# Window attention: values per eight columns of keys, shared by neighbouring blocks

## The diff under test

A block's 14 columns of keys are now cut into its first eight columns (112 keys) and the other six (84 keys), instead of twice seven (98 and 98). Each group of eight columns of the row has its values made once, into one of four slots of a single tile. A block multiplies with its own group and the next one, and of the next one only the first six columns meet probabilities that are not zero. So a block makes one new group, the first block of a row two. ScalarE's copy of the values is 128 columns wide, 256 in the first block of a row. The rows of the PSUM banks of the turned probabilities that are not written are set to zero at the start. The turned input strips are written to PSUM in another order (every fourth element) so that ScalarE reads and writes them with four neighbouring elements innermost.

```diff
-KHALF = NKEY // 2
+KEYS_A = BS * WIN
+KEYS_B = NKEY - KEYS_A
...
-        value = [sb(f"value{i}", [128, 2, C]) for i in range(2)]
+        value = sb("value", [128, 4, C])
...
-            for buf in xwin + kwin + probT + value:
+            for buf in xwin + kwin + probT + [value, *probT_ps]:
...
-                            dve.tensor_copy(probT[m % 2][0:KHALF, 2:4].rearrange("k p h q -> k (p h q)"), probT_ps[1][0:KHALF, :]
+                            dve.tensor_copy(probT[m % 2][0:KEYS_A, 2:4].rearrange("k p h q -> k (p h q)"), probT_ps[1][0:KEYS_A, :]
...
-                if j < 2:
-                    src = src.rearrange("c (r w) -> c r w", r=ROWS)
-                elif j < 4:
+                if j < 4:
                     src = src.rearrange("c (w r) -> c w r", r=ROWS)
...
-                    keep_strip(done, j, xwin[slot][:, HALO:HALO + W, rows].rearrange("c w r -> c r w"))
+                    keep_strip(done, j, xwin[slot][:, HALO:HALO + W, rows])
...
-                            act.activation(probT[m % 2][0:KHALF, 0:2].rearrange("k p h q -> k (p h q)"), probT_ps[0][0:KHALF, :], ACT.Copy
+                            act.activation(probT[m % 2][0:KEYS_A, 0:2].rearrange("k p h q -> k (p h q)"), probT_ps[0][0:KEYS_A, :], ACT.Copy
...
-                            act.activation(value[m % 2][0:KHALF].rearrange("k h c -> k (h c)"), value_ps[0:KHALF, :], ACT.Copy
-                                           ).then_inc(value_kept, 1)
+                            vc = m % NBC
+                            first, n_new = ((0, 2) if vc == 0 else ((vc + 1) % 4, 1))
+                            keys = KEYS_B if vc == NBC - 1 else KEYS_A
+                            act.activation(value[0:keys, first:first + n_new].rearrange("k h c -> k (h c)"), value_ps[0:keys, 0:C * n_new],
+                                           ACT.Copy).then_inc(value_kept, 1)
...
-                    for k in range(2):
+                    for k, keys in enumerate((KEYS_A, KEYS_B)):
                         at = 256 * (p % 2) + 128 * k
-                        last = pe.transpose(probT_ps[half][0:KHALF, at:at + 128], prob[m % 4][:, p, KHALF * k:KHALF * k + KHALF], ident[:])
+                        last = pe.transpose(probT_ps[half][0:keys, at:at + 128], prob[m % 4][:, p, KEYS_A * k:KEYS_A * k + keys], ident[:])
...
-                        last = pe.transpose(strip_ps[:, W * r:W * r + W], xhat[:, ROWS * j + r, :], ident[:])
+                        last = pe.transpose(strip_ps[:, r:ROWS * W:ROWS], xhat[:, ROWS * j + r, :], ident[:])
...
-                            for k in range(2):
-                                last = pe.matmul(value_ps[0:KHALF, C * k:C * k + C],
-                                                 xwin[v % SLOTS][:, BS * vc + WIN // 2 * k:BS * vc + WIN // 2 * (k + 1), :].rearrange("c k r -> c (k r)"),
+                            for k, col in enumerate((0, 1) if vc == 0 else (vc + 1,)):
+                                cols = min(BS, PADW - BS * col)
+                                last = pe.matmul(value_ps[0:cols * WIN, C * k:C * k + C],
+                                                 xwin[v % SLOTS][:, BS * col:BS * col + cols, :].rearrange("c k r -> c (k r)"),
...
-                                                     value[m % 2][:, k, 32 * p:32 * p + 32], probT[m % 2][:, p, k, :], start=(k == 0),
+                                                     value[:, (m % NBC + k) % 4, 32 * p:32 * p + 32], probT[m % 2][:, p, k, :], start=(k == 0),
```

## What the kernel has to compute

```python
BS, HS, NH = (8, 3, 8)
WIN = BS + 2 * HS            # 14
DQK = 16
DV = 16
q = x @ q_w.T                # (B, NH, blocks, 64, DQK) after the reshape
kv = x @ kv_w.T
kv = jnp.pad(kv, ((0, 0), (HS, HS), (HS, HS), (0, 0)))
ri = (np.arange(nhb) * BS)[:, None] + np.arange(WIN)[None, :]
ci = (np.arange(nwb) * BS)[:, None] + np.arange(WIN)[None, :]
kvw = kv[:, ri]
kvw = kvw[:, :, :, ci]       # every block's own 14 x 14 window
...
attn = jnp.einsum('bhnqd,bhnkd->bhnqk', q * SCALE, k) + bias
attn = jnp.where(valid, attn, -jnp.finfo(attn.dtype).max)
attn = jax.nn.softmax(attn, axis=-1)
out = jnp.einsum('bhnqk,bhnkd->bhnqd', attn, v)
...
return out @ proj_w.T + proj_b
```

## Baseline

| what | value |
|---|---|
| time, median of three runs | 9682.26 us |
| time of the profiled execution | 9646.93 us |
| its span | 9645.2 us |
| TensorE matmul busy in the span | 7623.2 us (79%) |
| VectorE busy | 6363.2 us (66%) |
| ScalarE busy | 4891.8 us (51%) |
| from 5100 to 8700 us (3600 us): TensorE, VectorE, ScalarE, GpSimd busy | 3244.61, 2269.53, 2803.24, 2066.45 us |
| mean granted TensorE clock there, as a share of full speed | 0.94 |

### Its profile

The page is one execution under the profiler, slowest core; times in us unless marked ns, Lnnn a source line. Parts: engine busy times, 40 slices in busy tenths (PEclk is TensorE's granted clock), DMA queues, the critical chain, the costliest instruction groups (busy, mean ns, idle before and its releaser), DMA issues. The chain is left out here.

```text
span 9645.2 us, 369222 instructions
## 1 busy us (share of the span) xinstructions
PE 7623.2 (79%) x141914; PEld 5789.9 (60%) x141914; DVE 6363.2 (66%) x22160; ACT 4891.8 (51%) x15052; POOL 2840.0 (29%) x2469
## 2 busy tenths in 40 slices
PE   6777777777777776639398989999898979896658
PEld 5666666666666664229266656666566656663248
DVE  7777777777767777980366656666566656667951
ACT  3333334333333333320187867877687868784310
POOL 0000000000000001220265655555565646563221
PEclk9889889888989897555599989999899989996555
DMA  2333323333333332233011111111111111112232
GB/s 73 82 79 79 86 76 85 79 78 86 78 82 80 79 85 77 81 83 105 20 28 29 28 28 27 25 32 26 28 31 27 30 31 28 29 29 58 81 92 74
DMA packets 1115468, 562.47 MB, mean 58 GB/s; under 512 B 455664, under 2 KB 1077812, under 8 KB 1113840
## 3 DMA queue, kind: packets, MB, share of 16 engines
q1 hardware_dynamic: 1109744, 535.27, 21.8%
q0 software_dynamic: 4096, 4.17, 0.2%
HBM read 375.83 MB, written 162.33 MB: 56 GB/s over the span
## 5 line engine op out<-in xcount | busy, mean ns | idle before, releaser
L1330 POOL TENSOR_TENSOR c_prob<-c_prob,c_inv 128x784 f32<-128x784 f32 x1024 | 1528.3, 1492 | 1493.5 <-DVE c_inv L1445 1493.5
L1527 ACT ACTIVATE c_prob<-c_score,c_low 128x196 f32<-128x196 f32 x4096 | 1815.6, 454 | 89.4 <-DVE c_low L1385 89.4
L430 ACT ACTIVATE c_V<-c_v_ps 128x512 f32<-128x512 f32 x1224 | 732.4, 598 | 2039.7 <-PE c_v_ps L517 2034.5
L517 PE MATMUL c_v_ps<-c_wv,c_xT 128*32 128x128 f32 x39168 | 1474.5, 292 | 110.8 <-issue 109.9
L517 PEld LDWEIGHTS c_v_ps<-c_wv,c_xT 128*32 128x32 f32 x39168 | 1197.4, 118 | 377.7 <-issue 262.7
L223 DVE TENSOR_TENSOR c_band<-c_A,c_mask 128x2016 f32<-128x2016 f32 x612 | 1349.4, 2252 | 0.0
L1567 PE MATMUL c_probT_ps<-c_ident,c_prob 128*98 128x128 f32 x8192 | 1137.5, 283 | 0.0
L537 PE MATMUL c_acc_ps<-c_band,c_V 128*32 128x60 f32 x34816 | 759.6, 229 | 412.2 <-DVE c_band L223 360.0
L1567 PEld LDWEIGHTS c_probT_ps<-c_ident,c_prob 128*98 128x98 f32 x8192 | 873.5, 130 | 239.4 <-issue 211.0
L537 PEld LDWEIGHTS c_acc_ps<-c_band,c_V 128*32 128x32 f32 x34816 | 655.8, 118 | 501.7 <-DVE c_band L223 264.8
L1445 DVE RECIPROCAL c_inv<-c_total 128x4 f32<-128x4 f32 x1024 | 179.7, 176 | 1160.6 <-ACT c_prob L1527 630.7
(11 more groups left out here) (203 smaller groups left out, 12448.1 us busy)
## 6 DMA issues: line engine op xcount, KB each, us to landing
att_hbm<-c_att SPq DMA_DIRECT2D x136, 648.0 KB
c_A<-att_hbm SPq DMA_DIRECT2D x1088, 72.0 KB, 2.3
c_xs<-x SPq DMA_DIRECT2D x72, 512.0 KB, 4.5
c_xin<-xp SPq DMA_DIRECT2D x69, 512.0 KB, 5.6
c_xres<-xp SPq DMA_DIRECT2D x68, 512.0 KB
x<-c_xout SPq DMA_DIRECT2D x68, 512.0 KB
f_xg<-x SPq DMA_DIRECT2D x68, 512.0 KB, 4.2
f_xg<-out SPq DMA_DIRECT2D x68, 512.0 KB, 4.1
```

The source lines that it names most:

```text
L430: act.activation(dst.rearrange("p j c -> p (j c)"), v_ps[f % 2][:], ACT.Copy).then_inc(v_kept, 1)
L517: last = pe.matmul(v_ps[f % 2][32 * p:32 * p + 32, C * t:C * t + C], xT[u][di][:, 4 * j + dj:4 * j + dj + 4, :].rearrange("c w r -> c (w r ...
L1330: pool.tensor_tensor(prob[m % 4][:], prob[m % 4][:], bcast(inv[m % 4][:], 2, NKEY), ALU.mult).then_inc(prob_ready, 1)
L1527: last = act.activation(prob[m % 4][:, p, :], score[m % 2][:, p, :], ACT.Exp, bias=low[m % 4][:, p:p + 1], scale=-1.0, accum_out=total[m % ...
```

## Forecast, written ahead of the run

A two-block loop through ScalarE's attention copy and TensorE's value matmuls was taken as the bound: 0.39 us a pair, six pairs a row (2.34 us), 64 rows, 150 us; 9682 - 150 = 9532 us, predicted 9530 us, between 9455 and 9605 us.

## Measured

Run time stayed within half a per cent, down by 0.47%.

| | before | after |
|---|---|---|
| time, median of five runs | 9674.86 us | 9626.03 us |
| span of the profiled execution | 9645.2 us | 9624.3 us |
| ScalarE, first to last copy of an input strip (the second convolution but for its ends) | 4761.9 to 8702.0: 3940.1 us | 4775.5 to 8681.6: 3906.1 us |

The ratio is 0.9953, with a 95% interval of 0.9934 to 0.9971: about 49 us less. The forecast was 9530 us.

A forecast was written before the change was run, and what follows sets the result against it.

The forecast's parts named there:

- Four value matmuls become two: Second convolution, TensorE: two of four value matmuls of 0.145 us each go, saving about 0.29 us a block.
- The transposes of 112 and 84 keys: Second convolution, TensorE: same number of transposes and as many keys as twice 98, so counted as unchanged.
- ScalarE's half of the loop: Block with a strip copy: shrinks only by the value copy, from 0.37 us towards 0.27 us, about 0.10 us.
- a pair of blocks saves 0.39 us: Two blocks, 7.17 us before: 0.10 us through ScalarE plus 0.29 us through TensorE, instead of 0.58 us.
- TensorE's half: The other half of the two-block loop, through TensorE: gains the full 0.29 us.
- one loop, through the attention copy: Two blocks, 7.17 us between probability copies: ScalarE up to its attention copy, then TensorE from its next value matmuls.
- Nothing from the first blocks of a row: Row's first blocks: VectorE busy 15.42 of 17.00 us, TensorE waits 1.98 us; no gain counted, the wait only grows.
- The sixth pair: Blocks 4 to 15 of a row: counted as six pairs, all saving, together 2.34 us a row.
- The clock as the way to a slower kernel: Longer wait for VectorE keeps TensorE's granted clock down longer, ending near 9725 us; slower given 0.04.
- the forecast loss of 3 us a row: Each row, from TensorE's lowered clock: a loss of 3 us or more would eat the gain.

## Review

### Why the prediction was wrong

The main cause: the pace of the blocks with strips was set by a loop that contains none of the work that the change removes. The input, key and query strips share a PSUM bank with the projection. A strip could not start before VectorE had added the last projection; VectorE did so only behind the reciprocal and the bias of its step; the reciprocal waited for ScalarE's exponentials; and those came behind ScalarE's copy of the strip before. Round that loop, two blocks took 7.17 us before the change and 7.17 us after it, while the value matmuls of each block fell by about 0.2 us (from 0.53 to 0.32 us in one block of a pair, from 0.58 to 0.39 us in the other). With the shared values alone the kernel took 9672 us against 9683 us before (ratio 0.9988, 0.9976 to 1.0000). The 49 us that the whole change gained came from its re-ordered input strips: with these alone the kernel took 9626.5 us.

Point by point.

- *Four value matmuls become two, about 0.29 us a block.* Too large: 0.19 to 0.21 us were saved between their start and the attention matmuls'. The remaining two cost 0.32 to 0.39 us together, more than half of what four did. The transposes of 112 and 84 keys took as long as those of twice 98, 1.08 to 1.09 us for eight.
- *ScalarE's half of the loop shrinks by 0.10 us, TensorE's by 0.29 us, so a pair of blocks saves 0.39 us.* ScalarE's half did: from its probability copy to TensorE's value matmuls it was 3.51 us before (7002.97 to 7006.48) and 3.41 us after (7002.21 to 7005.62). TensorE's half is the step that failed. From the value matmuls to the next probability copy it was 3.66 us before (7006.48 to 7010.14) and 3.76 us after (7005.62 to 7009.38): the strip in it waits for VectorE's addition, and the pair saved nothing. The prediction weighed TensorE's work against one loop, through the attention copy. The loop through the shared bank was as long as TensorE's own work, to within 0.02 us: before the change the strip began 0.16 us after the addition's end, against the 0.14 us that it takes when it waits for nothing else. Two equal limits show as one busy engine without idle time; shortening one of them gives nothing. The gain went into waits: 0.28 us more ahead of the strip and 0.16 us more ahead of the projection.
- *Once the loop is opened.* With VectorE's addition moved ahead of the reciprocal and the bias, the pair fell from 7.17 to 6.87 us with shared values, 0.30 us, and stayed at 7.17 us with the old ones. The changed kernel with the addition moved took 9514 us, the one with old values and re-ordered strips 9553 us. So the shared values are worth 39 us there, and almost nothing in the order as it was. Of the 0.4 us that TensorE saves in a pair, about 0.15 us goes to another wait on the same bank: the projection's weight load is idle 0.35 us for the strip's copy, where it is 0.20 us without a wait.
- *Nothing from the first blocks of a row.* Right: VectorE was busy for 15.42 of 17.00 us both times, and TensorE's wait for it grew from 1.98 to 2.31 us. The sixth pair that the prediction counted in a row lies between its last strip and the next row's first, and there nothing was won either: 21.03 us both times. What its first strip waits for is again the addition behind a step's bias: with that moved ahead the stretch took 19.84 us, with the shared values or without.
- *The order of the turned strips was counted as nothing.* It was nearly all of the gain. ScalarE's copy fell from 1.05 to 0.73 us, twice a row; it is a part of the loop, and the projection also waited for it. With this order alone the kernel took as long as with the whole change (9626.5 and 9626.0 us). So that the kernel became faster, as forecast, was luck: the gain did not come from the work that the forecast rested on. At full clock, each of the two pairs behind such a copy fell from 6.72 to 6.47 us, which is 32 us in 64 rows; 57 us were measured against the kernel before (9683.2 us), with an interval of 43 to 77 us. Fewer rows at a low clock are a part of the rest, and what else is in it was not found.
- *The clock as the way to a slower kernel.* The wait for VectorE did grow, but the forecast loss of 3 us a row did not come. From a row's first input strip to the second, the granted clock was 0.79 or lower in 28 of 51 rows before the change, in 36 of 51 after it, and in 18 of 52 with the strips alone. Against the strips alone, the whole change was 0.3 us a row slower there (7.37 against 7.05 us, mean of 64 rows).

The strip fills all 512 columns of its bank, and the projection writes the first 128 of them, so each must wait until the other has been read. Putting the projection into columns of its own would not be enough in one bank: the Trainium skill (PSUM — Partial Sum Buffer, section "PSUM bank collisions raise a hardware error") says that TensorE's writes and another engine's reads of one bank and the same partitions must be kept apart by semaphores, even where the addresses differ. No run here shows that; what the traces show are the waits themselves, in both directions: 0.22 us of idle time of TensorE ahead of the strip, for the projection's reader, and 0.35 us ahead of the projection's weight load, for the strip's.

### What to carry to other kernels

An engine without idle time is not proof that it is the limit: follow each of its waits back around a whole period, and look for a loop of the same length that does not contain the work you mean to remove. A sign of such a tie is an instruction that starts just as late after its semaphore as one that had to wait (0.16 us against 0.14 us here). Where two stages share a buffer, the reader that frees it belongs as early as its data allow: moving one addition of 0.28 us ahead in VectorE's order was worth about 112 us here (9626 to 9514 us), more than twice what the whole change brought, and 73 us with the old values (9627 to 9553 us).

### What the hardware showed that was not expected

ScalarE's copy of 128 x 512 float32 values from PSUM took 1.05 us when it wrote single elements 14 apart along its inner axis, and 0.73 us when it wrote four neighbours at a time, with the same data moved. TensorE's four transposes took the same 0.65 to 0.66 us whether they wrote neighbouring elements of PSUM or every fourth.

The granted clock behind the row's longest wait changed from row to row. Of the rows that begin between 5300 and 8500 us, the time from the first input strip to the second was 6.5 us in 28 of 52 in the kernel with only the strips re-ordered, and in 11 of 51 with the whole change; the others were longer, up to 8.9 us. Windows of the changed kernel with VectorE's projection add moved ahead, from the first input strip to the second, and from that to the first key strip:

```profile
7030.40:7038.32 7.92, 7.56 (x76) 5.67 (x76) 5.49 (x30) 4.43 (x17) 5.43 (x5) 0.78 0.05 9
7038.32:7044.50 6.18, 6.10 (x80) 4.52 (x77) 4.84 (x23) 5.92 (x24) 4.89 (x5) 1.00 0.36 67
```

With the old values, the re-ordered strips and the early addition, the same first stretch:

```profile
7023.88:7030.78 6.90, 6.54 (x80) 4.91 (x80) 5.36 (x30) 5.23 (x22) 5.39 (x5) 1.00 0.08 14
```

The first of these lost about 1.3 us to a clock of 0.78, part of it at 1.2 GHz, after a wait of 1.31 us: in the rows of that kernel that kept a clock of 1.00 the same stretch mostly took 6.6 us. The last kept 2.4 GHz after 0.81 us, and in all but one of 53 rows of its kernel the clock there was 0.92 or higher. But the strips alone often kept it after 1.99 us, so the wait's length does not decide it alone, and these runs do not settle what does.
